# Second attention: the weighing of a unit moved from two heads of the next unit into one

## The chip, the cores and the metric

One core of a Trainium2 chip runs the whole program. The time is that of one execution on the device, in microseconds (us). TensorE is called PE here, VectorE DVE, ScalarE ACT, GpSimd POOL and SyncE SP.

## The reference

The input x has 4 sequences of 256 tokens with 128 features; a context has 4 x 512 tokens. Four parts follow one another, each added to x after a layer norm:

```
x = x + attention0(layernorm(x), ctx)      # 2 heads of 64, mask over keys
x = x + ffn0(layernorm(x))                 # token shift, sigmoid gate, relu squared
x = x + attention1(layernorm(x), ctx)      # 16 heads of 8, mask over keys
x = x + experts(layernorm(x))              # 8 experts, each token to the one with the largest logit
```

The change lies in attention1, the second attention:

```
scores = einsum('bhsd,bhtd->bhst', qh, kh) / sqrt(8)
scores = where(mask == 0, -1e9, scores)
out    = einsum('bhst,bhtd->bhsd', softmax(scores, -1), vh)   # "the weighing"
x     += (out joined over heads) @ wO.T + wO_b
```

## The kernel before

The second attention runs in 16 units, u = 0 to 15; a unit is one sequence (u // 4) and a group of four heads, j = 0 to 3. The scores are computed twice. Once by query (`scores_q`, L1226: two products with 512 columns, one for each half of the 256 queries) for the maxima, which DVE takes from them (`maxima` and `maximum`, L977: two per head, each with a short read-out of its result). It runs LEAD = 6 heads ahead. And once by key (`scores_k`: four products that write the mask, L1291, and four that add the scores, L1296), with the maxima already subtracted through extra rows of the queries. ACT turns the latter into exponentials (`exps`, L716). The weighing (`weigh`, L1310) multiplies them with the values: for each of four key tiles and four heads a product of 9 columns (8 values and a one for the sum), in F32, which PE runs as two instructions, 32 in all, placed in four strips of the array. The result lies in bank A. Then `copy_out` on ACT (L707) copies it, `turn_out` (L1091) transposes it and `normalise` on DVE (L1037, L1040) divides.

Each engine has its own stream of instructions in the order written in the program, and waits for the others through semaphores. On PE a unit reads: for each head j the scores by query of the head six further on, then the scores by key of (u, j). Behind these comes, for j = 0 and j = 1, half of the weighing of unit u - 1 (two of the four key tiles, 16 instructions each), for j = 2 `turn_max(u + 1)` (L1321), for j = 3 `turn_out(u - 1)`; last the jobs of the table BESIDE1, which belong to other parts: the first attention's tail and the feed-forward of the last sequences, and the routing of the first ones (`oT`, `wO`, `nT`, `lg`, `pos`). DVE does for each head its two maxima; at j = 1 also `minus_maximum`; at j = 0 `normalise(u - 2)`; then its share of the jobs in BESIDE1: `s4` (statistics, L780 to L785), `parts` (L865 to L868), `hot` (the one-hot of the routing, L901 to L912).

`scores_q` waits for `sq_used`: its bank (two of them, one for each half of the queries) must have been read by DVE's maximum of the head before. `scores_k` waits for the exponentials of two heads before (`exp1`). `weigh` waits for all exponentials of its unit, and claims bank A: the job that used A before must have been emptied. The order of these jobs is written in `jobs_in_order`. Behind router logits (`lg` in units 7, 11 and 14, in A) it is DVE's L903 of `hot` in the next unit's first head that empties A. `turn_out` and `turn_max` share bank M; `minus_max_rows` on ACT (L700) empties it.

The last unit's weighing (u = 15) follows after the loop, in one piece, between the first steps of the experts.

Of the kernel before, what the change touches and what calls it, by code (L numbers as in the profile page):

```python
# [128 lines left out]
def experts_parts():  # L129
    return [(s, part) for s in range(-2, STEPS + 1) for part in range(3)]  # L130
# [6 lines left out]
def scores_at(u):  # L137
    return (u + 4, u + 5) if u % 2 == 0 and u + 4 < N0 else ()


def jobs_in_order():

    jobs = [("lnT0", "A"), ("k0_0", "M"), ("q0", "A")] + [(f"S{v}", f"S{v}") for v in range(4)]
    jobs += [("lnT1", "A"), ("k0_1", "M"), ("q1", "A")]
    for u in range(SLOTS):
        jobs += [(f"S{v}", f"S{v % 4}") for v in scores_at(u)]
        jobs += [(f"{n}{b}", PLACE[n]) for n, b in EARLY0[u] if n in PLACE]
        if u < N0:
            jobs.append((f"T{u}", f"T{u % 2}"))
        jobs += [(f"{n}{b}", PLACE[n].replace("T", f"T{(u + 1) % 2}")) for n, b in LATE0[u] if n in PLACE]  # L150
        jobs += [(f"QS{n}", f"S{n % 4}") for n in range(*FIRST_Q.get(u, (0, 0)))]
    jobs.append(("X0", "M"))
    for u in range(UNITS):
        for j in range(GH):
            if j == 0 and u >= 1:
                jobs.append((f"W{u - 1}", "A"))
            if j == 2 and u + 1 < UNITS:
                jobs.append((f"X{u + 1}", "M"))
            if j == 3 and u >= 1:
                jobs.append((f"O{u - 1}", "M"))  # L160
            jobs += [(f"{n}{b}", MOVED.get((n, b), PLACE[n])) for n, b in BESIDE1.get((u, j), []) if n in PLACE]
    jobs += [(f"W{UNITS - 1}", "A"), (f"O{UNITS - 1}", "M")]
    for at in experts_parts():
        jobs += [(f"{n}{b}", "M") for n, b in BESIDE2.get(at, []) if n in PLACE]
    return jobs
# [9 lines left out]


JOBS, JOBS_AT = placed(jobs_in_order())


# [17 lines left out]
def build(nc, x_d, ctxT_d, m0_d, m1_d, m1k_d, w_d, moe_d, c_d, sel_d, out_d):  # L197
# [4 lines left out]
    with ExitStack() as ctx:  # L202
# [170 lines left out]
        def _(sp):  # L373
# [72 lines left out]
            def whose(ph, steps):  # L446

                lo = PHASE_STEPS[ph] + steps[0] - PHASE_AT[ph]
                _, r = nc.values_load_multi_w_load_instructions(experts[ph][:, lo:lo + len(steps)], engines=[sp.engine], min_val=0,
                                                                max_val=E - 1,  # L450
                                                                skip_runtime_bounds_check_because="the table is clamped to it")
                for k, s in enumerate(steps):
                    second[s] = r[k]
# [632 lines left out]
        def _(pe):  # L1086
# [174 lines left out]
            def scores_q(h):  # L1261

                u, j = h // GH, h % GH
                if u % 4 == 0 and j == 0:
                    batch_in(u // 4)
                for q in range(QT):
                    n = 2 * (h - LEAD) + q
                    if n >= 2:
                        pe.wait_ge(sq_used, n - 1)
                    else:  # L1270
                        copied(pe, ("K", "V")[q] + str(B - 1))
                    score_q(u, j, q, ps[:, 4 + q, :]).then_inc(sq_ready, 1)

            def scores_k(u, j):

                b, n = u // 4, 4 * u + j
                if j == 0:
                    copied(pe, f"X{u}")
                if u % 4 == 0 and j == 0:
                    pe.wait_ge(m1k_conv, b + 1)  # L1280
                if n >= 2:
                    pe.wait_ge(exp1, n - 1)
                else:
                    for c in range(2):
                        copied(pe, f"QS{2 * LEAD - 4 + 2 * n + c}")
                first = 2 * (j % 2)
                for c in range(2):
                    for half in range(2):
                        r = slice(64 * half, 64 * (half + 1))
                        o = slice(64 * (half ^ c), 64 * ((half ^ c) + 1))  # L1290
                        m.matmul(ps[o, first + c, :], identB[r, r], m1kb[r, b * KT + 2 * c:b * KT + 2 * c + 2, :].rearrange("p t q -> p (t q)"),  # L1291
                                 start=True, stop=False, skip_group_check=True)
                for c in range(2):
                    for t in range(2):
                        k = (u * GH + j) * SK + (2 * c + t) * P
                        last = m.matmul(ps[:, first + c, t * SQ:(t + 1) * SQ], kst[0:R, k:k + P],  # L1296
                                        qst[0:R, (u * GH + j) * SQ:(u * GH + j + 1) * SQ], start=False, stop=True, skip_group_check=True)
                last.then_inc(st_ready, 1)

            def weigh(u, half_of_keys):  # L1300

                b = u // 4
                if half_of_keys == 0:
                    claim(pe, f"W{u}")
                    pe.wait_ge(exp1, 4 * (u + 1))
                    if u % 4 == 0:
                        copied(pe, f"V{b}")
                for t in range(2 * half_of_keys, 2 * half_of_keys + 2):
                    for j in range(GH):
                        last = m.matmul(half(f"W{u}")[32 * j:32 * j + VW, :], v1[:, b * KT + t, u % 4 * GH + j, :], pt[:, u % 2, j, t, :],  # L1310
                                        start=t == 0, stop=t == KT - 1)
                if half_of_keys == 1:
                    filled(last, f"W{u}")

            def turn_max(u):

                claim(pe, f"X{u}")
                pe.wait_ge(negmax1, u + 1)
                out = half(f"X{u}")[:, 0:P].bitcast(BF16)
                for q in range(QT):  # L1320
                    last = m.transpose(out[0:MROWS, q * P:(q + 1) * P], nm1[:, u % 2, q, :, :].rearrange("p a j -> p (a j)"), identB)  # L1321
                filled(last, f"X{u}")

            def turn_out(u):

                claim(pe, f"O{u}")
                copied(pe, f"W{u}")
                transposes(f"O{u}", lambda q: osb[:, u % 2, q * P:(q + 1) * P], QT)

            turn_max(0)  # L1330
            for u in range(UNITS):
                for j in range(GH):
                    if GH * u + j + LEAD < GH * UNITS:
                        scores_q(GH * u + j + LEAD)
                    scores_k(u, j)
                    if j == 0 and u >= 1:
                        weigh(u - 1, 0)
                    if j == 1 and u >= 1:
                        weigh(u - 1, 1)
                    if j == 2 and u + 1 < UNITS:  # L1340
                        turn_max(u + 1)
                    if j == 3 and u >= 1:
                        turn_out(u - 1)
                    for kind, b in BESIDE1.get((u, j), []):
                        beside(kind, b)
# [152 lines left out]
```

## Time and profile before

| what | before |
|---|---|
| median of 3 runs | 308.83 us |
| lowest and highest | 306.36 and 310.95 us |
| the profiled execution | 308.67 us, of it span 306.9 us |
| mean granted PE clock | 0.945 |
| PE, DVE, ACT, POOL busy | 263.4, 188.1, 144.0, 92.1 us |

The span goes from the first to the last instruction. In a timeline each row has a start in us from the span's start, a length in us, the engine, the line in the kernel, the operation, what it writes and reads, and how many instructions are merged in the row; in brackets is the time for which the engine stood idle before, and who ended that. Rows of PE overlap by some hundredths, as products are pipelined and their ends are modelled; gaps are best read from start to start. The second attention goes from about 86 to 240 us.

### The profile page before, as it was taken

The page shows a single profiled execution, that of the slowest core. Times are in us where ns is not written, and L with a number is a line of the kernel's source. Part 1 is how long each engine was busy: PE and PEld are TensorE (multiplying, and loading weights), DVE is VectorE, ACT ScalarE, POOL GpSimd, SP SyncE. Part 2 cuts the span into 40 slices and gives each one's busy share as a digit, 9 for nine tenths or more (in the row PEclk, how much of TensorE's full clock was granted, in tenths as well). Part 3 has the DMA queues.
Part 4 walks back from the last instruction along what each step waited for, and adds up shares of the span by engine and source line. Part 5 has one row for each costly group of instructions (what it writes and reads, how often), then busy time and mean ns, then how long its engine had stood idle before and what let it go on. Part 6 is the DMA issues. An engine that isn't in the chain of part 4 may idle for free.

```text
span 306.9 us, 5874 instructions
## 1 busy us (share of the span) xinstructions
PE 263.4 (86%) x2048; PEld 131.9 (43%) x2048; DVE 188.1 (61%) x659; ACT 144.0 (47%) x273; POOL 92.1 (30%) x108
## 2 busy tenths in 40 slices
PE   0899998685979999999998999989998499758991
PEld 0355665463534344444433443333443255425551
DVE  3381957869697568677877778667771147423440
ACT  1257555342143556656465666555765133314340
POOL 2543691616002300003200202002145402665533
PEclk9999999799695899999999999999999879989998
DMA  6980556230847279510006999121028802666500
GB/s 187 419 380 0 138 140 147 83 103 2 185 108 160 65 240 317 142 34 2 0 2 181 368 383 293 44 76 36 0 51 276 355 2 80 210 227 187 173 19 7
DMA packets 20812, 44.69 MB, mean 146 GB/s; under 512 B 1670, under 2 KB 15757, under 8 KB 19824
## 3 DMA queue, kind: packets, MB, share of 16 engines
q1 hardware_dynamic: 9296, 30.63, 31.6%
q10 hardware_dynamic: 9824, 10.00, 11.1%
q0 software_dynamic: 1664, 3.69, 3.4%
q8 instruction: 17, 0.28, 0.4%
q14 instruction: 11, 0.09, 0.1%
HBM read 30.90 MB, written 13.93 MB: 146 GB/s over the span
## 4 chain that ended last, share of the span: by engine, by line
PE 44%; ACT 7%; DVE 7%; issue 6%; another core or an unknown queue 3%; POOL 1%; DMA 1%; POOLq 0%; DVEq 0%
PE banks L1310 9%; PE banks L1296 8%; PE banks L1226 7%; PE banks L1291 5%; PE banks L1376 5%; ACT p_region L716 4%; DVE scores_unused L977 3%; ACT q_region L700 3%; PE banks L1091 2%; PE banks L1403 2%; PE banks L1097 2%; DMA q_region<-binned_dram,mask_bias 1%; POOL out_dram L603 1%; PE banks L1392 1%
## 5 line engine op out<-in xcount | busy, mean ns | idle before, releaser
L977 DVE CUSTOM_DVE_ANT_0 scores_unused<-banks,mask_bias 128x512 bf16<-128x512 f32 x128 | 83.0, 688 | 26.8 <-PE banks L1226 26.0
L716 ACT ACTIVATE p_region<-banks 128x1024 f32<-128x1024 f32 x64 | 65.2, 1021 | 61.1 <-PE banks L1296 58.7
L487 POOL TENSOR_TENSOR ln_rstd<-ln_var_eps,minus_half 128x2 f32<-128x2 f32 x16 | 12.2, 764 | 126.0 <-DVE ln_var_eps L785 126.0
L1226 PE MATMUL banks<-k_region,q_region 80*128 80x512 bf16 x128 | 41.8, 402 | 1.9 <-DVE max L977 1.3
L1296 PE MATMUL banks<-q_region,k_region 80*128 80x256 bf16 x256 | 40.3, 282 | 0.0
L1310 PE MATMUL banks<-p_region,values 128*9 128x256 f32 x512 | 34.3, 388 | 2.3 <-DVE mask_bias L903 2.3
L1376 PE MATMUL banks<-k_region,q_region 128*64 x64 | 24.4, 508 | 5.9 <-issue 3.0
L1291 PE MATMUL banks<-mask_bias_by_key,ident_bf 64*64 64x512 bf16 x256 | 27.2, 409 | 0.8 <-ACT q_region L700 0.6
L1296 PEld LDWEIGHTS banks<-q_region,k_region 80*128 80x128 bf16 x256 | 20.2, 99 | 16.8 <-issue 15.0
L1377 PE MATMUL banks<-k_region,q_region 128*64 128x352 f32 x64 | 24.5, 509 | 0.0
L742 ACT ACTIVATE q_region<-banks 128x352 f32<-128x352 f32 x16 | 7.4, 463 | 32.3 <-PE banks L1377 23.2
L569 POOL DMA_INDIRECT binned_dram<-token_rows,mask_bias x8 | 8.2, 1023 | 47.5 <-issue 47.5
L603 POOL DMA_INDIRECT out_dram<-q_region x16 | 15.9, 996 | 18.2 <-DVE q_region L1076 14.4
L1064 DVE SCALAR_TENSOR_TENSOR q_region<-q_region,banks 128x352 f32<-128x352 f32 x16 | 8.3, 521 | 20.4 <-ACT q_region L742 13.8
L1226 PEld LDWEIGHTS banks<-k_region,q_region 80*128 80x128 bf16 x128 | 11.2, 102 | 17.6 <-issue 8.8
L1291 PEld LDWEIGHTS banks<-mask_bias_by_key,ident_bf 64*64 64x64 bf16 x256 | 7.4, 104 | 26.0 <-issue 16.3
L577 POOL DMA_INDIRECT q_region<-binned_dram,mask_bias x16 | 15.6, 973 | 9.4 <-issue 5.4
L1310 PEld LDWEIGHTS banks<-p_region,values 128*9 128x9 f32 x512 | 11.1, 90 | 16.4 <-issue 6.4
L1091 PE MATMUL banks<-constants,token_rows 128*128 128x128 f32 x32 | 7.4, 316 | 12.0 <-DVE token_rows L791 12.0
L700 ACT ACTIVATE q_region<-banks 8x1024 bf16<-8x1024 bf16 x16 | 16.0, 997 | 0.7 <-PE banks L1321 0.7
L1403 PE MATMUL banks<-k_region,q_region 128*64 (+1 forms) x96 | 13.9, 281 | 2.0 <-DVE q_region L1076 1.3
L1091 PE MATMUL banks<-constants,ctx_region 128*128 128x128 f32 x40 | 9.0, 309 | 6.1 <-ACT ctx_region L707 4.0
(146 smaller groups left out, 448.3 us busy)
## 6 DMA issues: line engine op xcount, KB each, us to landing
binned_dram<-ctx_region ACTq DMA_DIRECT2D x2, 4626.0 KB, 24.2
k_region<-experts_dram SPq DMA_DIRECT2D x17, 544.0 KB, 3.8
k_region<-k_parts_dram SPq DMA_DIRECT2D x4, 1152.0 KB
k_region<-experts_dram SPq DMA_DIRECT2D x1, 3808.0 KB, 18.6
q_region<-q_parts_dram SPq DMA_DIRECT2D x12, 192.0 KB
k_region<-mask1k_dram SPq DMA_DIRECT2D x1, 2048.0 KB, 11.9
k_region<-mask_dram SPq DMA_DIRECT2D x1, 2048.0 KB, 16.2
k_parts_dram<-q_region SPq DMA_DIRECT2D x4, 384.0 KB, 2.8
```

The costliest lines, as they stand in the source:

```text
L603: g.indirect_dma_start(out_d, bass.IndirectOffsetOnAxis(ap=gin[:, s - 1, 2 * D:ROW].bitcast(U32), axis=0), yo[:, (s - 1) % YBUFS, :], None ...
L700: emptied(a.activation(dst, src.unsqueeze(1).broadcast_to([MROWS, GH, SQ]), ACT.Copy), f"X{u}")
L716: a.activation(pt[:, u % 2, j, :, :].rearrange("p (c t) q -> p c (t q)", c=2), ps[:, c:c + 2, :], ACT.Exp, scale=float(D1) ** -0.5).then_i ...
L977: return v.tensor_tensor_reduce(out=junk[:, q, :], in0=scores, in1=m1b[:, QT * (u // 4) + q, :], scale=1.0, scalar=-3e38, op0=ALU.add, op1 ...
L1091: last = m.transpose(bank(job)[:, t * P:(t + 1) * P], src(t), ident)
L1226: return m.matmul(out, qst[0:R, (u * GH + j) * SQ + q * P:(u * GH + j) * SQ + (q + 1) * P], kst[0:R, (u * GH + j) * SK:(u * GH + j + 1) * ...
L1291: m.matmul(ps[o, first + c, :], identB[r, r], m1kb[r, b * KT + 2 * c:b * KT + 2 * c + 2, :].rearrange("p t q -> p (t q)"), start=True, sto ...
L1296: last = m.matmul(ps[:, first + c, t * SQ:(t + 1) * SQ], kst[0:R, k:k + P], qst[0:R, (u * GH + j) * SQ:(u * GH + j + 1) * SQ], start=False ...
L1310: last = m.matmul(half(f"W{u}")[32 * j:32 * j + VW, :], v1[:, b * KT + t, u % 4 * GH + j, :], pt[:, u % 2, j, t, :], start=t == 0, stop=t ...
L1376: m.matmul(ps[0:HALF, 4 + k - 2 * nxt, 0:I], ginT[:, nxt, 0:HALF], first, start=True, stop=True)
L1377: last = m.matmul(ps[HALF:P, 4 + k - 2 * nxt, 0:I], ginT[:, nxt, HALF:P], second, start=True, stop=True)
L1403: m.matmul(ps[0:HALF, 6, 0:P], hT[0:rows, nxt, c - HALF:c], first[0:rows], start=n == 0, stop=n == 2)
```

## The change

The two calls of `weigh` for unit u - 1 no longer stand behind the first and the second head of unit u, but both behind the second. The claim of bank A moves along in the order of the jobs.

```diff
--- before.py
+++ after.py
@@ -152,7 +152,7 @@
     jobs.append(("X0", "M"))
     for u in range(UNITS):
         for j in range(GH):
-            if j == 0 and u >= 1:
+            if j == 1 and u >= 1:
                 jobs.append((f"W{u - 1}", "A"))
             if j == 2 and u + 1 < UNITS:
                 jobs.append((f"X{u + 1}", "M"))
@@ -1333,9 +1333,8 @@
                     if GH * u + j + LEAD < GH * UNITS:
                         scores_q(GH * u + j + LEAD)
                     scores_k(u, j)
-                    if j == 0 and u >= 1:
+                    if j == 1 and u >= 1:
                         weigh(u - 1, 0)
-                    if j == 1 and u >= 1:
                         weigh(u - 1, 1)
                     if j == 2 and u + 1 < UNITS:
                         turn_max(u + 1)
```

## Rows read from the trace of the kernel before

**Rows 1.** The page, busy time of the engines and the chain by engine

```profile
PE 263.4 (86%) x2048; PEld 131.9 (43%) x2048; DVE 188.1 (61%) x659; ACT 144.0 (47%) x273; POOL 92.1 (30%) x108
...
PE 44%; ACT 7%; DVE 7%; issue 6%; another core or an unknown queue 3%; POOL 1%; DMA 1%; POOLq 0%; DVEq 0%
```

**Rows 2.** Waits of PE in 88 to 236: total us, times, longest

```profile
PE banks L1310 <- DVE mask_bias L903: 2.3, 2, 1.2
...
PE banks L1226 <- DVE max L977: 1.3, 3, 0.8
```

**Rows 3.** PE timeline, units 7 and 15: start us, us, engine, line, op, tensors

```profile
156.07 0.61 PE L1296 MATMUL banks<-q_region,k_region 80*128 80x256 bf16 x4
156.62 1.05 PE L1310 MATMUL banks<-p_region,values 128*9 128x256 f32 x16
157.60 0.61 PE L1226 MATMUL banks<-k_region,q_region 80*128 80x512 bf16 x2
...
161.97 0.39 PE L1226 MATMUL banks<-k_region,q_region 80*128 80x512 bf16 x1
162.58 0.39 PE L1226 MATMUL banks<-k_region,q_region 80*128 80x512 bf16 x1 [0.22 <-DVE max L977]
162.90 0.41 PE L1291 MATMUL banks<-mask_bias_by_key,ident_bf 64*64 64x512 bf16 x4
163.25 0.61 PE L1296 MATMUL banks<-q_region,k_region 80*128 80x256 bf16 x4
163.69 0.38 PE L1091 MATMUL banks<-constants,ctx_region 128*128 128x128 f32 x2
...
238.09 1.91 PE L1310 MATMUL banks<-p_region,values 128*9 128x256 f32 x32
```

**Rows 4.** DVE timeline, unit 7: read-outs of second maxima

```profile
156.96 0.08 DVE L977 DVE_READ_ACCUMULATOR2_ANT max<- 128x1 f32 x1
...
162.44 0.08 DVE L977 DVE_READ_ACCUMULATOR2_ANT max<- 128x1 f32 x1
```

**Rows 5.** PE timeline, unit 8, first head and weighing

```profile
165.15 0.61 PE L1296 MATMUL banks<-q_region,k_region 80*128 80x256 bf16 x4
166.92 1.05 PE L1310 MATMUL banks<-p_region,values 128*9 128x256 f32 x16 [1.16 <-DVE mask_bias L903]
```

**Rows 6.** DVE timeline, unit 8, the one-hot of the routing

```profile
166.51 0.36 DVE L903 SCALAR_TENSOR_TENSOR mask_bias<-banks,mask_bias,constants 128x8 f32<-128x8 f32 x2
...
167.20 0.37 DVE L912 TENSOR_SCALAR mask_bias<-mask_bias 128x8 bf16<-128x8 f32 x2
```

**Rows 7.** PE timeline, first weighing in units 2 and 14

```profile
109.84 1.05 PE L1310 MATMUL banks<-p_region,values 128*9 128x256 f32 x16
...
221.46 1.05 PE L1310 MATMUL banks<-p_region,values 128*9 128x256 f32 x16
```

**Rows 8.** DVE timeline, read-outs of second maxima, units 2 and 14

```profile
110.08 0.08 DVE L977 DVE_READ_ACCUMULATOR2_ANT max<- 128x1 f32 x1
...
222.22 0.08 DVE L977 DVE_READ_ACCUMULATOR2_ANT max<- 128x1 f32 x1
```

**Rows 9.** ACT timeline, unit 7, rows of minus maxima

```profile
162.45 1.00 ACT L700 ACTIVATE q_region<-banks 8x1024 bf16<-8x1024 bf16 x1
```

**Rows 10.** PE timeline, units 0 and 1, before and in the slow stretch

```profile
91.16 0.39 PE L1226 MATMUL banks<-k_region,q_region 80*128 80x512 bf16 x1 [0.84 <-DVE max L977]
...
99.64 1.90 PE L1310 MATMUL banks<-p_region,values 128*9 128x256 f32 x16
```

**Rows 11.** Windows: us, busy us and instructions of each engine, PEclk, DMA, GB/s

```profile
92.00:102.00 10.00, 10.00 (x53) 3.77 (x52) 6.36 (x25) 3.96 (x4) 3.65 (x5) 0.52 0.70 157
...
165.00:167.00 2.00, 0.84 (x12) 0.39 (x12) 1.90 (x12) 1.02 (x1) 0.00 (x0) 1.00 1.00 282
```

**Rows 12.** Chain of waits around the last unit: start us, us, what

```profile
230.69 2.35 another core or an unknown queue
...
238.58 4.84 another core or an unknown queue
```

## The prediction

> **What bounds the kernel now.** I read the page first, for the busy shares and the chain that ended last; then the PE engine's waits over the second attention; then the timelines of PE, DVE and ACT through its sixteen units; last the windows with the granted clock and the end of the chain. The page shows PE busy for 86% of the span and holding 44% of the chain, far ahead of any other engine [rows 1]. In the second attention PE issues almost without a hole: the waits of that stretch that bear on the change are 2.3 us before weighing products and 1.3 us before scores by query [rows 2]. So a change of order there is worth what it adds to or takes from PE's own stream. Two things can do that: a wait on another engine, and the short gap that PE leaves when it passes from one kind of product to another.
>
> One head of a unit is scores by query (two products, L1226), mask (L1291), scores by key (L1296). Scores by key start at 156.07, the weighing at 156.62: 0.54 later. A piece of 16 products takes 0.98 until the next scores by query at 157.60 [rows 3]. The two products of L1226 last 0.39 each and together 0.61, in most groups 0.60, so the second normally starts 0.21 after the first; the mask starts 0.32 after the second (162.58 to 162.90) [rows 3]. That second product may only start when DVE has read out the second maximum of the head before: the read-out starting at 162.44 let it go at 162.58, 0.14 later [rows 3, 4].
>
> **The change part by part.** Nothing is added or removed in number: each unit's 32 products, its transposes and its DMAs stay, no queue is passed, no buffer grows. In units 1 to 15, 16 products leave the place behind the first head's scores and join 16 others behind the second head's. SP, ACT and POOL keep their order; DVE too.
>
> *A, the wait on bank A.* In units 8 and 12 the place of the weighing was last used by router logits, which DVE empties (L903) only after its maxima and its normalising. In unit 8 the scores by key start at 165.15, so the weighing could start at 165.69, but starts at 166.92 [rows 5], right after L903 at 166.51 has run its 0.36 [rows 6]: 1.23 us. The list of waits has it twice, 2.3 in all [rows 2]; by start times 2 x 1.23 = 2.46. What is late next? After the change PE goes on with the second head: by the same steps its scores by key start at 166.73 and the weighing at 167.27, 0.40 after the place comes free at 166.87. In unit 12 the same steps leave 0.40. So the wait should vanish whole: **-2.46 us**. DVE's one-hot work ends at 167.57 [rows 6], its two maxima then fit under the 1.84 of the weighing.
>
> *B, fewer passages.* One piece of 32 lasts 1.91 in the trace's last unit, against 1.05 for 16 [rows 3]. As 16 hand over 0.07 before their end (1.05 against 0.98), 32 cost 1.84 where two pieces cost 1.96: -0.12. Also the first head's scores by key are now followed by scores by query. No row shows that passage running free. Nearest below is scores by key followed by a transpose, 163.25 to 163.69, 0.44; nearest above the passage to the weighing, 0.54 [rows 3]. I take 0.45, because like the transpose, the scores by query use the full width of 128 columns: another -0.09. With both, -0.21 to -0.22 per unit; in the 13 units 2 to 14, **-2.86 us**. The Trainium skill bears on the passage that no row shows (TensorEngine Tiling, Key Properties): changing the tiling mode drains the engine, changing only the tile does not. Scores by query and by key share one form here (80 x 128), so by the rule there is no drain and the low end holds; with a drain the sum below would be about 0.3 us higher, because most units wait for DVE at that place anyway.
>
> *C, the wait on the maxima.* The weighing behind the first head covered DVE's second maximum. Without it PE is back at the second product of L1226 at (weighing's old start + 0.12), which is 0.45 - 0.54 + 0.21. In unit 2 the weighing starts at 109.84 and the read-out at 110.08, so the product goes at 110.22 instead of 109.96: 0.26 [rows 7, 8]. In unit 7 it is 157.10 instead of 156.74, 0.36 [rows 3, 4]. In unit 14 DVE is late, as it does a layer norm's statistics first: 221.46 and 222.22 give 0.78 [rows 7, 8]. Over units 2 to 14, with 165.69 and 202.32 for units 8 and 12: 0.26, 0.21, 0.26, 0.09, 0.56, 0.36, 0.26, 0.26, 0, 0.37, 0.26, 0.26, 0.78, together **+3.93 us**. It can't hide: PE is in order and nothing stands between. DVE's later work of the two heads is covered by the longer weighing.
>
> *D, one stall shorter.* In unit 7 DVE splits the queries behind the second head's maxima and is late for the third; PE then waits at the fourth (161.97, then 162.58 instead of 162.18). With more cover in the second head DVE is in time: 0.4 less. But the transpose that starts at 163.69 needs a bank that ACT empties until 163.45 [rows 3, 9], so only about 0.2 is kept: **-0.19 us**.
>
> *Units 1 and 15.* Unit 1 runs at the lower of the two clock levels, 1.2 GHz, until about 102.6; there DVE is ahead and only B counts, partly at the lower level: about -0.15. Unit 15 has no scores by query left, so of B only the -0.12 stays. Together **-0.27 us**.
>
> ACT at no cost: the second head's scores by key need the exponentials of the last head of the unit before, which end 0.5 us or more ahead of the new, earlier start. Were that cover gone, it would cost that overlap's shortfall, a few tenths per unit.
>
> Sum: -2.46 - 2.86 + 3.93 - 0.19 - 0.27 = **-1.85 us** at the end of the second attention. From there the chain runs through PE and ACT into the experts [rows 12], started by PE's and DVE's signals, so I let the tail move along whole. Against the profiled execution (308.67, of which 306.9 span and 1.8 around it) that gives 306.8. The median before, 308.83, is 0.16 above this execution, the runs shown lie from 306.36 to 310.95.
>
> **The rivals.**
> 1. *B does not come.* If 32 products cost 1.96 and the new passage 0.54, C falls to 2.85 (each wait is 0.09 shorter) and B, D and the last term to nothing: -2.46 + 2.85 = +0.4, giving **309.1**. For it: both gains are hundredths of a us per passage. Against: the single piece of 32 in the trace.
> 2. *The clock: slower than before.* At 91.16 PE had waited 0.84 for DVE's maximum [rows 10], and from 92 to 102 the granted clock was 0.52 [rows 11], the lower level. The change puts such waits, up to 0.78, between first and second heads. A fall as long as that one takes back half its ten us: -1.85 + 4.8 = +2.9, **311.6**; it decides from 3.7 us at the lower level. Against it: an idle time of 1.16 us in 165 to 167 left the clock at 1.00 [rows 5, 11], and the new waits are shorter. The Trainium skill (TensorE: Matmul & The Clock Gate, Why this matters for your kernels) warns that idle gaps between bursts of matmuls drop the clock; the row of 165 to 167 shows one that did not. A small form: unit 1's weighing starts at 99.64 [rows 10] and the clock is up 3.0 later; if the rise follows it, it comes 2.5 us later and takes back 1.25: **308.1**.
> 3. *The tail keeps it.* ACT stands 2.35 us at 230.69 and 4.84 us at 238.58 for something the trace does not name [rows 12], while weights of experts are loaded. If these ends do not move with PE, the gain is lost: **308.7**. If they shrink as the work in front meets the loads at another point, a further 2 us go: **304.8**.
>
> **How the numbers follow.** The forecast gets 0.55 (own range 305.8 to 307.8), rival 1 0.15, the clock 0.08 for the fall and 0.07 for the late rise, the tail 0.10 kept and 0.05 shorter. I predict 306.8 us. From 304.4 to 310.0 the range holds all but the clock's fall and the outer edge of the run-to-run spread. Faster or slower by over 2% (6.2 us, about what a measurement of this kernel can tell from no change) needs two of these at once: faster 0.03, within 2% 0.94, slower 0.03.
>
> **What would show it.** A right: no wait of L1310 on L903 left. B: 32 products within 1.84 to the next, and 0.45 from scores by key to a free L1226. C: L1226 waiting on DVE in the second head of most units, 0.2 to 0.4 in the plain ones, most in 6 and 14. D: no wait at unit 7's fourth head. The tail: 2.35 and 4.84 again, shifted. Wrong if granted clock falls below 1.00 between 103 and 230, if the exponentials become what PE waits for, or if the gaps of ACT after the units differ by more than the whole sum.

## The result, and the profile after

| | before | changed |
|---|---|---|
| median (10 runs each) | 309.66 us | 303.47 us |
| lowest and highest | 306.36 and 312.30 | 300.83 and 308.62 |
| the profiled execution, its span | 308.67, 306.9 | 306.96, 305.2 |
| mean granted PE clock of it | 0.945 | 0.940 |

The ratio is 0.9793, with a 95% interval of 0.9745 to 0.9840. It leaves out the changed kernel's runs of 306 us and more (granted clock 0.939 to 0.940, the profiled execution among them) and compares those with 0.959 to 0.974, so the profile shows the work on PE, but not the time of the median. Forecast were 306.8 us, with a range from 304.4; the measured median lies 0.9 us below the range.

The page of the changed kernel, busy time and chain by engine, beside [rows 1]; PE bounds it as before:

```profile
PE 261.6 (86%) x2048; PEld 134.1 (44%) x2048; DVE 187.5 (61%) x659; ACT 144.0 (47%) x273; POOL 92.4 (30%) x108
...
PE 46%; DVE 10%; ACT 7%; another core or an unknown queue 4%; issue 3%; POOL 1%; POOLq 0%; DVEq 0%; ACTq 0%
```

What PE waits for in 86 to 235 us of the changed kernel (total us, times, longest); it answers to [rows 2]:

```profile
PE banks L1226 <- DVE max L977: 2.1, 7, 0.8
PE banks L1091 <- ACT q_region L700: 1.7, 5, 0.6
```

The 2.3 us of L1310 on L903 are gone, the waits of L1226 on the maxima have grown. PE's timeline of unit 7 and of unit 8's start, the counterpart of [rows 3, 5]:

```profile
156.17 0.61 PE L1296 MATMUL banks<-q_region,k_region 80*128 80x256 bf16 x4
156.62 0.38 PE L1226 MATMUL banks<-k_region,q_region 80*128 80x512 bf16 x1
157.20 0.39 PE L1226 MATMUL banks<-k_region,q_region 80*128 80x512 bf16 x1 [0.20 <-DVE max L977]
157.52 0.41 PE L1291 MATMUL banks<-mask_bias_by_key,ident_bf 64*64 64x512 bf16 x4
157.86 0.61 PE L1296 MATMUL banks<-q_region,k_region 80*128 80x256 bf16 x4
158.40 1.91 PE L1310 MATMUL banks<-p_region,values 128*9 128x256 f32 x32
160.25 0.60 PE L1226 MATMUL banks<-k_region,q_region 80*128 80x512 bf16 x2
...
162.15 0.60 PE L1226 MATMUL banks<-k_region,q_region 80*128 80x512 bf16 x2
...
163.75 0.44 PE L1091 MATMUL banks<-constants,ctx_region 128*128 128x128 f32 x2
164.10 0.58 PE L1192 MATMUL banks<-weights,mask_bias 128*128 128x8 f32 x4
164.54 0.59 PE L1226 MATMUL banks<-k_region,q_region 80*128 80x512 bf16 x2
...
165.85 0.86 PE L1226 MATMUL banks<-k_region,q_region 80*128 80x512 bf16 x2
...
167.52 1.91 PE L1310 MATMUL banks<-p_region,values 128*9 128x256 f32 x32
```

From scores by key to scores by query it takes 0.45 (156.17 to 156.62), the piece of 32 takes 1.85, and the second product stands until 157.20 for the maximum whose read-out DVE begins at 157.06, 0.14 earlier:

```profile
157.06 0.08 DVE L977 DVE_READ_ACCUMULATOR2_ANT max<- 128x1 f32 x1
```

The slow stretch around unit 1, in the windows of the changed kernel (the granted clock is the third number from the end), beside [rows 11]:

```profile
84.00:92.00 8.00, 6.29 (x38) 2.66 (x37) 7.63 (x31) 3.19 (x4) 0.55 (x1) 0.93 0.37 107
92.00:104.00 12.00, 12.00 (x69) 4.57 (x68) 6.35 (x23) 4.86 (x5) 4.77 (x7) 0.50 0.53 120
104.00:108.00 4.00, 3.88 (x28) 1.62 (x27) 2.62 (x8) 2.67 (x5) 0.00 (x0) 0.94 0.00 0
```

### The profile page after: what moved, and what is told of

Read it like the earlier page. It is cut to its first block, busy times and chain, and to the rows that moved or that the text cites. A ratio compares the mean times of both kernels' runs of the same rounds, so it can differ in the third digit from the quotient of the medians.

```text
span 305.2 us, 5874 instructions
## 1 busy us (share of the span) xinstructions
PE 261.6 (86%) x2048; PEld 134.1 (44%) x2048; DVE 187.5 (61%) x659; ACT 144.0 (47%) x273; POOL 92.4 (30%) x108
## 4 chain that ended last, share of the span: by engine, by line
PE 46%; DVE 10%; ACT 7%; another core or an unknown queue 4%; issue 3%; POOL 1%; POOLq 0%; DVEq 0%; ACTq 0%
PE banks L1310 10%; PE banks L1296 7%; DVE scores_unused L977 7%; PE banks L1375 6%; PE banks L1226 6%; PE banks L1291 4%; ACT p_region L716 4%; PE banks L1402 3%; ACT q_region L700 3%; PE banks L1091 2%; PE banks L1097 2%; PE banks L1391 1%; PE banks L1382 1%; PE banks L1192 1%
## 5 line engine op out<-in xcount | busy, mean ns | idle before, releaser
L1226 PE MATMUL banks<-k_region,q_region 80*128 80x512 bf16 x128 | 43.8, 404 | 3.2 <-DVE max L977 2.1
L1310 PE MATMUL banks<-p_region,values 128*9 128x256 f32 x512 | 32.7, 395 | 0.0
L1226 PEld LDWEIGHTS banks<-k_region,q_region 80*128 80x128 bf16 x128 | 12.5, 103 | 17.5 <-DVE max L977 11.6
L1310 PEld LDWEIGHTS banks<-p_region,values 128*9 128x9 f32 x512 | 12.9, 93 | 14.9 <-issue 5.2
```

The costliest lines, as they stand in the source:

```text
L1226: return m.matmul(out, qst[0:R, (u * GH + j) * SQ + q * P:(u * GH + j) * SQ + (q + 1) * P], kst[0:R, (u * GH + j) * SK:(u * GH + j + 1) * ...
```

## The experiments

Two theories stood against each other. Order: only waits and passages on PE count, as forecast. Clock: the surplus over the forecast comes from PE's granted clock. A third, that the gaps in the tail shrink, was tried along. The kernels gave this (us; each line beside runs of the kernel before on the same chip):

| kernel | median, range | granted clock of its runs | before, median | ratio (95%) |
|---|---|---|---|---|
| whole change | 308.00, 301.61 to 309.74 | two 0.965, four 0.932 to 0.942 | 311.31 | |
| unit 1 only | 309.72, 306.68 to 313.02 | 0.927 to 0.952 | 311.31 | 1.0001 (0.9952 to 1.0050) |
| all but unit 1 | 303.89, 300.73 to 311.30 | 0.933 to 0.967 | 311.31 | 0.9716 (0.9627 to 0.9806) |
| units 8 and 12 only | 304.36, 300.62 to 305.69 | 0.945 to 0.966 | 311.31 | 0.9742 (0.9652 to 0.9833) |
| before, filled in unit 0 | 306.44, 304.45 to 308.96 | 0.944 to 0.962 | 308.87 | 0.9922 (0.9880 to 0.9964) |
| changed, filled in unit 0 | 301.85, 300.62 to 304.17 | 0.958 to 0.965 | 308.87 | 0.9774 (0.9725 to 0.9822) |
| before, filled in units 8, 12 | 307.96, 303.40 to 309.59 | four 0.945, two 0.959 and 0.961 | 308.87 | 0.9882 (0.9817 to 0.9947) |
| gaining units | 302.02, 300.79 to 306.03 | four 0.959 to 0.966, two 0.950 | 308.87 | 0.9795 (0.9738 to 0.9852) |
| before, filled in all three | 305.12, 303.72 to 306.24 | 0.955 to 0.962 | 309.50 | 0.9856 (0.9813 to 0.9900) |
| gaining units, filled in unit 0 | 302.32, 301.12 to 305.27 | five 0.959 to 0.966, one 0.946 | 309.50 | 0.9755 (0.9713 to 0.9797) |
| before, filled in all three, again | 304.08, 303.40 to 306.67 | 0.955 to 0.966 | 308.60 | 0.9870 (0.9832 to 0.9908) |
| changed, filled in unit 0, again | 301.64, 301.43 to 302.79 | 0.965 to 0.968 | 308.60 | 0.9776 (0.9744 to 0.9809) |

The kernel before ran 56 times beside these, and no run had a clock above 0.951.

For the traces one mark per unit is enough: the start of the transposed maxima (L1321 in the numbering of before). Mark u is that of the maxima for unit u, which PE transposes in the third head of unit u - 1; so from mark 8 to mark 9 lies unit 8's change, and from mark 2 to mark 14 lie those of units 2 to 13. Stretches in us:

| profile | 1 to 2 | 7 to 8 | 8 to 9 | 12 to 13 | 14 to 15 | 2 to 14 |
|---|---|---|---|---|---|---|
| before | 12.41 | 8.57 | 10.38 | 10.53 | 8.32 | 111.60 |
| changed | 13.85 | 8.72 | 9.19 | 9.35 | 8.87 | 109.69 |
| whole change, again | 8.67 | 8.71 | 9.20 | 9.35 | 8.87 | 109.69 |
| all but unit 1 | 8.86 | 8.72 | 9.20 | 9.34 | 8.88 | 109.70 |
| unit 1 only | 13.84 | 8.56 | 10.38 | 12.06 | 8.32 | 113.12 |
| units 8 and 12 only | 12.33 | 8.57 | 9.19 | 9.34 | 8.32 | 109.22 |
| before, filled in unit 0 | 8.86 | 8.57 | 11.91 | 13.36 | 8.32 | 115.96 |
| before, filled in units 8, 12 | 12.42 | 8.56 | 10.39 | 10.53 | 8.32 | 111.60 |
| before, filled in all three | 8.86 | 8.57 | 10.38 | 10.53 | 8.32 | 111.60 |
| gaining units | 8.86 | 8.71 | 9.20 | 9.35 | 8.32 | 109.02 |

**The whole change again.** No edit.

> The changed kernel itself, once more, for a profile and for the granted clock of each run beside its time. Order theory (waits and passages on PE, as forecast): about -1.6 us between units 2 and 14 in any run, and nothing that would explain a median 6 us below. Clock theory: the rest comes from PE's granted clock, so the runs with a mean clock near 0.96 are 4 to 6 us shorter than those near 0.94, and in such a run the stretch from about 92 to 104 us, at the lower level in the kernel before and in the profile of after, is shorter or gone. Tail theory: the two gaps of ACT near 231 and 239 us (2.35 and 4.84 us before) are what is shorter, at the same clock in front.

Two runs with a clock of 0.965 took 301.61 and 302.45, four with 0.932 to 0.942 took 307.67 to 309.74. The trace is of a high one, and its windows hold no slow stretch:

```profile
92.00:104.00 12.00, 11.65 (x102) 5.19 (x103) 10.54 (x40) 7.41 (x9) 5.30 (x7) 1.00 0.65 156
```

From mark 2 to mark 14 it takes 109.69 us with a high clock as with a low one, 1.91 less than before. So the order's gain is the same in both, and unit 1 (8.67 against 13.85) carries 5.2 us between the two. The tail carries little: from mark 15 to the end it takes 80.98 and 80.19, and the 4.91 us gap of ACT in the low trace is 4.82 in the high one.

```profile
232.71 4.82 another core or an unknown queue
```

The slow stretch begins in unit 0, ahead of every instruction that the change moves, and the wait in front of it [rows 10] stands in the high trace too, with no fall behind it:

```profile
91.38 0.39 PE L1226 MATMUL banks<-k_region,q_region 80*128 80x512 bf16 x1 [0.84 <-DVE max L977]
```

What differs comes earlier, in parts that no kernel here changes: the places at which the clock was low ahead of the second attention. Two windows of before, then of the whole change again:

```profile
62.00:63.00 1.00, 1.00 (x7) 0.59 (x4) 0.70 (x2) 0.38 (x1) 0.00 (x0) 1.00 0.55 162
76.00:77.00 1.00, 0.56 (x3) 0.52 (x4) 0.90 (x2) 0.00 (x0) 0.77 (x2) 0.50 0.00 0
...
62.00:63.00 1.00, 1.00 (x7) 0.24 (x3) 0.71 (x2) 0.00 (x0) 0.00 (x0) 0.50 0.54 159
76.00:77.00 1.00, 0.00 (x0) 0.00 (x0) 1.00 (x2) 0.00 (x0) 0.92 (x2) 1.00 0.00 0
```

The eight traces in which unit 0 is not filled split by this. With 0.50 at 76 to 77 us (before, changed, "unit 1 only", "units 8 and 12 only", "before, filled in units 8, 12") the slow stretch follows; with 1.00 there (this one, "all but unit 1", "gaining units") it does not. The order of the weighing differs within both groups.

**Unit by unit.** The order is chosen by unit; the three sets are unit 1 alone, all others, and units 8 and 12.

```diff
...
-                    if j == 0 and u >= 1:
+                    if j == (1 if u in IN_ONE_PIECE else 0) and u >= 1:
                         weigh(u - 1, 0)
                     if j == 1 and u >= 1:
                         weigh(u - 1, 1)
...
```

The claim of bank A in the order of the jobs goes by the same set.

> Only unit 1 weighs in one piece in its second head; units 2 to 15 as before. Order theory: -0.15 us, no difference from before. Clock theory, if the order of unit 1, which stands in the stretch of low clock, decides: this one edit gives most of the surplus, about -4 us in the runs with a high clock, and the spread of times of the whole change; or +1.4 us where the clock comes up later, as the profile of after has it.

> Units 2 to 15 weigh in one piece, unit 1 in two as before. Order theory: -1.7 us (the forecast without its term for unit 1), all runs alike. Clock theory with unit 1 as the cause: -1.3 to -1.9 us and the clock of every run as in the kernel before, about 0.945. If the surplus comes from later units or the tail, this keeps the whole -6 us.

> Only units 8 and 12, where the weighing waited for bank A, weigh in one piece. Order theory: twice 1.23 us gained, less 0.04 us lost in each, about -2.4 us by the forecast's own terms (308.7 becomes 306.3). If the wait on bank A only moves, no difference. Clock theory adds nothing here.

Unit 1 is not the cause: alone it changes nothing (1.0001), and all the others keep the whole gain. It does make the slow stretch longer where that comes, 13.84 us against 12.41. Units 8 and 12 alone gain 111.60 - 109.22 = 2.38 us in the trace, the 2.4 expected, and still the runs lie 2.6% below before. Their trace does not show the rest as a price of these two waits: it has the slow stretch (12.33), and of the 5.8 us by which its span is shorter than that of before, 2.15 lie ahead of mark 0 (at 83.41 and 85.56) and 1.3 behind mark 15, where both run the same code. Over all traces mark 0 lies between 83.41 and 86.46, so two single executions can differ by that much before the second attention starts. But that a wait for bank A can cost more than its length, the trace of "unit 1 only" shows by chance. In it unit 12 waits for bank A as before, and the clock falls behind the wait. PE's timeline (this kernel has one line more, so L1311 is the weighing and L904 empties bank A), then the windows:

```profile
202.97 1.82 PE L1311 MATMUL banks<-p_region,values 128*9 128x256 f32 x16 [1.16 <-DVE mask_bias L904]
204.72 1.03 PE L1227 MATMUL banks<-k_region,q_region 80*128 80x512 bf16 x2
```

```profile
200.00:202.00 2.00, 1.81 (x14) 0.85 (x14) 1.25 (x5) 0.81 (x2) 0.00 (x0) 1.00 0.73 191
202.00:204.00 2.00, 1.03 (x12) 0.47 (x16) 1.47 (x13) 0.87 (x1) 0.00 (x0) 0.78 0.24 95
204.00:206.00 2.00, 2.00 (x14) 0.26 (x6) 0.53 (x1) 0.00 (x0) 0.00 (x0) 0.50 0.00 0
206.00:208.00 2.00, 2.00 (x28) 0.83 (x25) 1.12 (x6) 0.99 (x1) 0.00 (x0) 0.87 0.02 4
```

Sixteen products take 1.82 there in place of 1.05, and unit 12 to 13 takes 12.06 in place of 10.53: 1.5 us on top of the wait.

**Filling the idle time.** If idle time on PE is what lowers the clock, it must help to keep PE busy in it, with no wait taken away. Each spare product is 128 x 128 with 512 columns and goes into the bank that the next mask overwrites.

```diff
...
+                    if u == 0 and j == 1:
+                        for c in range(2):
+                            copied(pe, f"QS{2 * LEAD - 2 + c}")
+                        fill(4)
...
+                    if j == 0 and u in (8, 12):
+                        pe.wait_ge(exp1, 4 * u)
+                        fill(5)
...
```

> The kernel before, with four spare products on PE ahead of unit 0's second scores by query, where PE otherwise stands idle for 0.84 us (their result is overwritten by the next mask). Clock theory: the stretch at the lower level from about 92 to 104 us, which follows that wait, is gone or rarer; unit 1 from its own transposed maxima to unit 2's takes 8.7 us, as in the two profiles without the stretch, in place of 12.4 (3.7 us less), and the faster runs lie near 305. Order theory: no difference from before, as nothing is taken off PE's stream.

> The changed kernel with the same four spare products in unit 0. Clock theory: the runs of the changed kernel near 307, which had the stretch, go away and its times gather near 302 to 303; against the kernel before with the same spare products the difference is that of the order of the units, -1.4 to -1.9 us, plus what the waits of units 8 and 12 cost in clock. Order theory: the same -1.9 us and no difference from the changed kernel.

> The kernel before, with five spare products on PE in units 8 and 12 where it stands idle 1.16 us for bank A. The wait itself stays, only PE is not idle in it. Clock theory: a fall of the clock behind these waits, seen once in unit 12 (202 to 208 us, about 1.5 us lost), is gone: 1 to 2 us less in a part of the runs, and the slowest runs vanish. Order theory: no difference from before, or a few hundredths of a us more where the spare products end after the wait.

> The kernel before with both fillings: spare products on PE in unit 0 and in the two waits for bank A in units 8 and 12. All waits stay, PE is idle in none of the three. If the granted clock is the missing part: none of the three places is followed by a fall, unit 8 to 9 takes 10.4 us and unit 12 to 13 10.5 us (11.9 and 13.4 with the first filling alone), and the times gather near 303.5, that is the changed kernel with its filling (301.85) plus the 1.9 us that the order itself is worth. If the falls of units 8 and 12 come from something else, the times stay near 306.4, as with the first filling alone.

Unit 0 filled, the kernel before loses its slow stretch (8.86 for unit 1) but gains only 2.4 us in the median. Five of its twelve runs have a clock of 0.955 to 0.962 and took 304.45 to 305.19, near the 305 expected; seven have 0.944 to 0.950 and took 306.24 to 308.96. The trace is of one of the seven (308.74), and there the clock falls behind the waits of units 8 and 12, 11.91 and 13.36 us in place of 10.38 and 10.53. Unit 8's wait and the windows after both:

```profile
162.99 1.65 PE L1310 MATMUL banks<-p_region,values 128*9 128x256 f32 x16 [1.16 <-DVE mask_bias L903]
```

```profile
164.00:167.00 3.00, 3.00 (x22) 0.77 (x18) 1.60 (x6) 0.00 (x0) 0.00 (x0) 0.55 1.04 273
200.00:204.00 4.00, 2.84 (x23) 0.62 (x22) 1.92 (x14) 1.02 (x1) 0.00 (x0) 0.61 0.16 64
204.00:207.00 3.00, 3.00 (x25) 0.96 (x24) 1.39 (x6) 1.02 (x1) 0.00 (x0) 0.50 0.01 3
```

The changed kernel with the same filling has no run above 304.17 and no clock below 0.958: its runs near 307 are gone, as the clock theory had it.

Units 8 and 12 filled, and unit 0 not, two of six runs come to a clock of 0.96 (303.40 and 304.63) and four stay at 0.945 (307.56 to 309.59). With all three filled, every run has 0.955 or more and the median is 4.4 us below before, though mark 2 to mark 14 still takes 111.60 us: keeping PE busy in the three places was worth that much, with every wait left as it was. Expected was 303.5; 305.12 is 1.6 more, and 304.08 on another chip. PE in unit 8 of that kernel (second run), with the filling (L1333) in the place of the idle time:

```profile
161.17 1.25 PE L1333 MATMUL banks<-mask_bias_by_key,ident_bf 128*128 128x512 bf16 x5
162.50 1.05 PE L1310 MATMUL banks<-p_region,values 128*9 128x256 f32 x16
```

**The order alone.** Both kernels with filled waits, side by side on one chip.

> The kernel before with spare products in all three places, beside the changed kernel with its one filling, on one chip: what the order alone is worth where the clock is kept up in both. If the order is worth the forecast's 1.85 us, the two lie 1.5 to 2.2 us apart (about 0.994). If it is worth the 3.3 us by which they differed on two chips, 0.989.

> The changed kernel with four spare products in unit 0, for the comparison with the kernel before with spare products in all three places: 1.5 to 2.2 us less than that one if the order alone is worth the forecast, about 3.3 less if not; in the traces, unit 1's to unit 15's transposed maxima take 127.2 us here and 128.8 us there in either case.

304.08 against 301.64, 2.4 us; the lowest runs, 303.40 and 301.43, are 2.0 apart, the two traces 1.5 us between the marks 1 and 15 (128.77 and 127.23) and 1.6 in the span (301.6 and 300.0). That is nearer to the forecast of 1.85 than to 3.3, with the medians some tenths above it.

**Only the units that gain.** One piece in units 5, 7, 8, 10, 12 and 15, with and without the filling of unit 0.

> One piece only in the units where the forecast's terms add up to a gain: 5, 7, 8, 10, 12 and 15; the others as before. Order theory: -0.13 - 0.05 - 1.19 - 0.22 - 1.19 - 0.12 = -2.9 us against before, so 0.5 us below units 8 and 12 alone and 1 us below the whole change in runs of the same clock. Clock theory: as units 8 and 12 alone, since their waits are gone and unit 1 keeps its old order: the long form of the slow stretch (13.8 us for unit 1 in place of 12.4) does not come.

> One piece only in units 5, 7, 8, 10, 12 and 15, and the four spare products in unit 0. Clock theory: the runs near 305 to 306 of this order go away, the times gather near 301, and against the changed kernel with its filling (301.85) the terms of the forecast leave 1 us: the waits on the maxima in units 6, 11 and 14 are not paid. If those terms do not hold, no difference from it.

The marks 1 to 15 of the filled kernel take 126.20 us, the 1.0 less than 127.22 that was expected, but the times don't show it: 302.32 here, 301.85 and 301.64 for the changed kernel filled, intervals overlapping. In its trace the clock fell within 220 to 232 us (0.50 from 224 to 228), a place where it held in the others, and behind mark 15 it took 83.39 us where the unfilled one took 80.50. The steadiest version tried is the changed one with four spare products in unit 0: lower than before by 2.2 to 2.3% on both chips, and without the runs of 306 us and more. It was not run beside the unfilled changed kernel on one chip.

## Why the prediction was wrong, step by step

*A* was right as a wait and incomplete as a price. The wait of L1310 on L903 is gone in both units, the weighing comes at 167.52, 0.54 after its scores by key, and 8 to 9 and 12 to 13 are 1.19 and 1.18 us shorter (forecast 1.23 less 0.04). What is late next is nothing. But the wait had a second price, which the step left out: in a part of the runs the clock falls behind it, for 1.5 us in units 8 or 12 and 2.8 in unit 12 at worst.

*Rival 2 is where the forecast failed*, and with it the term for unit 1. Both took the clock of one execution for that of all: the sum keeps unit 1 at the lower level until about 102.6 before and after, and the rival lets the clock only fall, so a gain from the clock, the larger part of the change in the median, stands nowhere. The rival put the danger into the new waits, and dismissed it because "an idle time of 1.16 us in 165 to 167 left the clock at 1.00". That was one execution. In two others this wait of unit 8, or the same one of 1.16 us in unit 12, was followed by the lower level. The row showed that a fall need not come, not that it can't; the waits to be removed were the ones to be asked about.

What the runs showed in its place: six of the changed kernel's first twelve runs, and two of six later ones, reach a clock of 0.959 to 0.974, where the kernel before never got above 0.951 in 56. Between the trace of before and the high one of the changed kernel the span falls by 6.3 us; unit 1, without its slow stretch, gives 3.7 of it, the new order from mark 2 to mark 14 gives 1.9. Filling the three places without taking a wait away gives 4.4, so PE's idle time in these places is what the clock's part came from.

How the order lets runs get there is an inference. It can't remove the slow stretch, which begins ahead of it. But of the three traces in which A's waits stand unfilled none is free of a fall: one has it behind unit 0, one behind units 0 and 12, and one, with unit 0 filled, behind units 8 and 12. The first two have 0.50 at 76 to 77 us, the third 1.00, like the traces of the changed order that lack the slow stretch. So the kernel before seems to pay in either case, behind unit 0 or behind A's waits, and the changed kernel only in the first. The runs agree: 0.955 and more comes in none of 56 runs of the kernel before, in five of twelve with unit 0 filled, in two of six with units 8 and 12 filled, in all with both. There is no trace of the kernel before itself with 1.00 at 76 to 77 us; one would settle it.

The Trainium skill's warning (TensorE: Matmul & The Clock Gate, Why this matters for your kernels), that idle gaps between bursts of matmuls drop the clock, is written of longer gaps; in these rows it holds for some of 1.16 us, and it spoke for the change, not against it.

The rival's small form did come: in runs with the slow stretch, unit 1 takes 13.85 us in place of 12.41, 1.4 more where 1.25 was worked out for the whole of it. It takes all of the order's gain back in the changed kernel's low trace: from mark 1 to mark 15 it has 132.41 us, before 132.33. That this execution, at 306.96, lies beside the forecast of 306.8 is therefore luck: its mark 0 comes 1.64 us earlier (83.92 and 85.56), ahead of all that was changed.

*B* was right: 0.45 for the passage (156.17 to 156.62) and 1.85 for the piece of 32. The rule of the Trainium skill (TensorEngine Tiling, Key Properties), by which a change of tile without a change of mode does not drain the engine, agrees with that row: 0.45 against 0.54 to the weighing.

*C* was right: in unit 7 the second product goes at 157.20 and the stretch grows by 0.15 (forecast 0.14); in unit 14 it grows by 0.55 (0.56). No later work hides it.

*D* brought nothing. The wait at unit 7's fourth head is gone (162.15, one group of 0.60), the transpose still waits for ACT, as foreseen, and comes 0.19 earlier after mark 8 (2.08 us in place of 2.27). But then the logits at L1192 start 0.35 after the transpose, where it was 0.22 before, and from mark 8 to unit 8's first scores by query both kernels take 2.87 us. The step left out ACT's next copy (L663), which the logits need: it ends 2.29 us after mark 8 in both traces. That this holds the logits was not tried by an edit.

*The sum.* For units 2 to 13 and D the terms give -2.14, without D -1.95; the trace has -1.91. With a filled unit 0 the order alone came out at 2.0 to 2.4 by the runs and 1.5 to 1.6 by the traces, forecast 1.85. *The tail* moved along, within 1 us (81.14 us behind mark 15 before, 80.98 and 80.19 after): ACT's second gap is 4.91 and 4.82 us where it was 4.84; the first, 2.35, is no longer on the chain.

## What to carry to other kernels

Where PE bounds the work, a wait of about one microsecond on it can cost twice: its length, and in some executions the lower clock after it. One trace in which the clock held does not show that it holds in other executions: look at the clock of every run, and compare runs of the same clock. Where such a wait can't be removed, a few products without use in its place can be worth more than the length of the wait: the three fillings gave 4.4 us here, in waits of 1.16, 1.16 and 0.84, with every wait left as it was.

## What the runs showed of the hardware

From the filling of unit 0 I had expected only a gain; instead its trace has the fall of the clock in units 8 and 12 and not in unit 0, with the same instructions in units 8 and 12 as before. Behind the same wait it comes in one execution and not in another, and in the eight traces with unit 0 unfilled it goes with the clock's earlier course: the wait of 0.84 us in unit 0 was followed by the lower level in the five that had 0.50 at 76 to 77 us, and in none of the three that had 1.00. What sets that earlier course stays open. The last profile of the gaining units, with its fall within 220 to 232 us, shows that other places remain.
